# x0 without a copy in DRAM: gathered rows go by DMA into the x0 buffer, shifted tiles are loaded out of that buffer

**Profiler page.** One profiled execution on the slowest core, in us unless ns is written; L12 is line 12 of the kernel. 1 busy time (PEld: TensorE's weight loads), 2 busy tenths in 40 slices (PEclk: granted clock), 3 DMA queues, 4 the chain that ended last, 5 costly groups with the idle time before them and its releaser, 6 DMA issues.

```text
span 1137.4 us, 17481 instructions
## 1 busy us (share of the span) xinstructions
PE 1096.1 (96%) x4502; PEld 762.9 (67%) x4502; DVE 856.5 (75%) x1472; ACT 908.8 (80%) x3274; POOL 688.1 (60%) x612
## 2 busy tenths in 40 slices
PE   1899999999999999999999999999999999999999
PEld 0676666666767767676767767666666776666655
DVE  3597989897884778888887578888787577877750
ACT  1585798888986789898987689898888588889961
POOL 7888898886766357667583456858586331333230
DMA  6736433333435323433243432322343623312020
GB/s 224 202 87 156 114 87 77 87 77 85 114 96 150 82 72 77 104 77 86 76 123 91 137 86 77 86 78 75 86 122 78 168 56 86 91 32 73 1 112 0
DMA packets 53496, 107.81 MB, mean 95 GB/s; under 512 B 11505, under 2 KB 25201, under 8 KB 52498
## 3 DMA queue, kind: packets, MB, share of 16 engines
q1 hardware_dynamic: 36994, 87.71, 28.4%
q10 hardware_dynamic: 8208, 16.86, 4.7%
q0 software_dynamic: 8192, 2.11, 2.0%
HBM read 102.44 MB, written 4.20 MB: 94 GB/s over the span
## 4 chain that ended last, share of the span: by engine, by line
PE 76%; ACT 11%; issue 1%; DMA 1%; DVE 0%; ACTq 0%
PE acc L746 18%; PE y_act_ps L835 12%; PE y_act_ps L839 12%; PE y_act_ps L837 12%; ACT batch_sb L526 11%; PE y_dve_ps L835 5%; PE g_ps L807 4%; PE y_dve_ps L837 4%; PE y_dve_ps L839 4%; PE g_ps L790 3%; DMA w_sb<-in_w 1%; PE y_act_ps L868 1%; ACT g_sb L495 0%; PE acc L898 0%; PE y_dve_ps L898 0%
## 5 line engine op out<-in xcount | busy, mean ns | idle before, releaser
L526 ACT ACTIVATE batch_sb<-y_act_ps,x0t_sb 128x128 f32<-128x128 f32 x3072 | 821.7, 461 | 141.7 <-PE y_act_ps L839 132.4
L410 POOL TENSOR_TENSOR acc<-acc 128x768 f32<-128x768 f32 (+2 forms) x192 | 252.1, 1313 | 325.9 <-DVE acc L718 315.7
L692 DVE SCALAR_TENSOR_TENSOR batch_sb<-y_dve_ps,x0t_sb,batch_sb 128x128 f32<-128x128 f32 x1024 | 287.1, 342 | 194.8 <-PE y_dve_ps L839 194.6
L396 POOL DMA_INDIRECT xg<-in_table,rows_chunk x256 | 337.2, 1317 | 71.3 <-issue 64.0
L835 PE MATMUL y_act_ps<-w1h,x1h 128*128 128x512 f32 x768 | 350.4, 456 | 4.8 <-issue 1.9
L839 PE MATMUL y_act_ps<-w1h,x1l 128*128 128x512 f32 x768 | 301.4, 393 | 0.0
L837 PE MATMUL y_act_ps<-w1l,x1h 128*128 128x512 f32 x768 | 300.3, 391 | 0.0
L746 PE MATMUL acc<-z,w_sb 128*128 128x512 f32 x510 | 240.8, 592 | 3.1 <-DVE z L636 3.1
L718 DVE TENSOR_TENSOR acc<-acc,batch_sb 128x1536 f32<-128x1536 f32 x128 | 230.0, 1797 | 8.8 <-ACT batch_sb L526 1.0
L835 PEld LDWEIGHTS y_act_ps<-w1h,x1h 128*128 128x128 f32 x768 | 144.3, 188 | 78.5 <-ACT batch_sb L526 33.8
L837 PEld LDWEIGHTS y_act_ps<-w1l,x1h 128*128 128x128 f32 x768 | 144.8, 188 | 47.0 <-issue 23.9
(11 more groups left out here) (77 smaller groups left out, 595.1 us busy)
## 6 DMA issues: line engine op xcount, KB each, us to landing
xs<-x_scratch SPq DMA_DIRECT2D x256, 256.0 KB, 3.8
w_sb<-in_w ACTq DMA_DIRECT2D x52, 256.0 KB, 3.8
g_sb<-in_w SPq DMA_DIRECT2D x2, 2048.0 KB, 11.7
xg<-in_table,rows_chunk POOLq DMA_INDIRECT x256, 5.4
x_scratch<-xg SPq DMA_DIRECT2D x64, 64.0 KB
xi<-x_scratch SPq DMA_DIRECT2D x30, 128.0 KB, 2.7
xs<-x_scratch SPq DMA_DIRECT2D x30, 128.0 KB, 2.7
batch_sb<-in_w ACTq DMA_DIRECT2D x3, 1024.0 KB, 6.8
```

The costliest lines, as they stand in the source:

```text
L396: nc.gpsimd.indirect_dma_start(out=xg[:, s, j * DIM:(j + 1) * DIM], out_offset=None, in_=table, in_offset=bass.IndirectOffsetOnAxis(ap=row ...
L410: nc.gpsimd.tensor_tensor(acc[:, par, 0:width, :], acc[:, par, 0:width, :], acc[:, par, width:2 * width, :], ALU.add).then_inc(folded, 1)
L526: last = nc.scalar.activation(batch_sb[:, b, i, n * H:(n + 1) * H], y_act_ps[i][:, n * H:(n + 1) * H], ACT.Copy, scale=scale_of(par, q, f))
L692: last = nc.vector.scalar_tensor_tensor(out=slot, in0=y_dve_ps[j % 2][:, n * H:(n + 1) * H], scalar=scale_of(par, q, f), in1=slot, op0=ALU ...
```

**Starting point.**

| | us |
|---|---|
| time, median of 3 runs | 1139.93 (1137.85 to 1141.35) |
| the profiled execution, its own time | 1139.21 |
| its span in the profile | 1137.4 |
| TensorE matmul (PE) busy | 1096.1 (96%) |
| VectorE (DVE) busy | 856.5 (75%) |
| ScalarE (ACT) busy | 908.8 (80%) |
| GpSimd (POOL) busy | 688.1 (60%) |
| SyncE queue q1, share of 16 DMA engines | 28.4% |

**Task.**

```python
e = stack([tbl_f[ids[:, f]] for f in range(64)], axis=1)      # 512 x 64 x 16, called x0
x_vec, outs = e, []
for W, b in params:                                          # three layers, 128 outputs each
    z = einsum('bhd,bfd->bhfd', x_vec, e)
    z = z.reshape(B, h * f, d)
    x_vec = einsum('oc,bcd->bod', W, z) + b[None, :, None]
    outs.append(x_vec.sum(axis=2))
h = concatenate(outs + [dense_ctx], axis=1)
h = maximum(h @ W_top1 + b_top1, 0.0)
h = maximum(h @ W_top2 + b_top2, 0.0)
y = h @ W_top3
```

**Change tried.** The DRAM buffer and the stores into it are gone. Each half (128 columns by 64 fields) of a gathered slot goes by DMA from `xg` into `xi`, two times for the two copies. `xs` is loaded from `xi`, at a partition offset of the shift: one DMA for each tile and each half of the partitions, 34 a chunk instead of 18 (in each half of chunk 0 34 instead of 10). Since `xs` is read from `xi`, the columns 256 to 511 of a chunk's `xi` are loaded only when the previous chunk's last item is made, and its `xs` after `xi` has landed. The diff, cut to its core:

```diff
-        x0_dram = nc.dram_tensor("x0_scratch", (GC, 2 * FIELDS, NC), F32, kind="Internal").ap()
...
+        def xi_count(g, c):
+
+            return 128 * (GC // 2) * g + (128 * (c // 2 + 1) - (64 if c % 2 == 0 else 0))
+
...
             load_w1(0)
 
-            def store_x0(uses, s):
+            def load_xi(s, uses, par, made):
 
                 sp.wait_ge(gathered[s], slot_gathers(s, uses))
-                for m in range(2):
-                    store_half(s, m)
-
-            def store_half(s, m, rows=None):
+                load_xi_half(s, par, 0, xi_loaded[par])
+                sp.wait_ge(z_ready, made)
+                load_xi_half(s, par, 1, xi_loaded[par])
+
+            def load_xi_half(s, par, m, loaded):
+
                 for b2 in range(2):
-                    dst = rows[m][:, b2 * P:(b2 + 1) * P] if rows else x0_dram[s, :, (2 * m + b2) * P:(2 * m + b2 + 1) * P]
-                    src = xg[b2 * FIELDS:(b2 + 1) * FIELDS, s, m * P:(m + 1) * P]\
-                        .unsqueeze(1).to_broadcast([FIELDS, 2, P])
-                    sp.dma_start(dst.rearrange("(copy f) n -> f copy n", f=FIELDS), src).then_inc(x0_stored[s], 16)
-
-            x0_first = [bass.AP(x0_dram.tensor, x0_dram.offset + m * 2 * FIELDS * HALF,
-                                [[HALF, 2 * FIELDS], [1, HALF]]) for m in range(2)]
-
-            def load_xi(s, par):
-                for s2 in range(2):
-                    sp.dma_start(xi[s2 * FIELDS:(s2 + 1) * FIELDS, par, :],
-                                 x0_dram[s, 0:FIELDS, :]).then_inc(xi_loaded[par], 16)
-
-            def load_xs(s, r):
-                tiles = item_tiles(r)
-                for s2 in range(2):
-                    src = x0_dram[s, T0 * s2 + tiles[0]:T0 * s2 + tiles[0] + FIELDS, :]
-                    src = bass.AP(src.tensor, src.offset, [[NC, FIELDS], [1, len(tiles) * NC]])
-                    sp.dma_start(xs[s2 * FIELDS:(s2 + 1) * FIELDS, r % ZRING, 0:len(tiles), :]
-                                 .rearrange("p t n -> p (t n)"), src).then_inc(xs_loaded[r % ZRING], 16)
+                    cols = slice((2 * m + b2) * P, (2 * m + b2 + 1) * P)
+                    for copy in range(2):
+                        sp.dma_start(xi[copy * FIELDS:(copy + 1) * FIELDS, par, cols],
+                                     xg[b2 * FIELDS:(b2 + 1) * FIELDS, s, m * P:(m + 1) * P]).then_inc(loaded, 16)
+
+            def load_xs(par, r):
+                for n, t in enumerate(item_tiles(r)):
+                    for s2 in range(2):
+                        sp.dma_start(xs[s2 * FIELDS:(s2 + 1) * FIELDS, r % ZRING, n, :],
+                                     xi[T0 * s2 + t:T0 * s2 + t + FIELDS, par, :]).then_inc(xs_loaded[r % ZRING], 16)
 
             def load_chunk(g, c, items):
 
                 s = c % GC
                 if items[0] == 0:
-                    sp.wait_ge(x0_stored[s], 64 * g + 64 * (c // GC + 1))
-                    load_xi(s, c % 2)
+                    load_xi(s, g + c // GC + 1, c % 2, at(g, c, ITEMS, EXTRA))
+                    sp.wait_ge(xi_loaded[c % 2], xi_count(g, c))
                 for r in items:
-                    sp.wait_ge(z_ready, at(g, c, ITEMS, r - ZRING + 1 + EXTRA))
-                    load_xs(s, r)
+                    if r >= ZRING:
+                        sp.wait_ge(z_ready, at(g, c, ITEMS, r - ZRING + 1 + EXTRA))
+                    load_xs(c % 2, r)
 
             def load_half(m):
 
                 cols = slice(m * HALF, (m + 1) * HALF)
-                for s2 in range(2):
-                    sp.dma_start(xi[s2 * FIELDS:(s2 + 1) * FIELDS, 0, cols], x0_first[m][0:FIELDS, :])\
-                        .then_inc(xi_loaded[0] if m else xi_first_loaded, 16)
                 for k in range(m * HALF_ITEMS, (m + 1) * HALF_ITEMS):
-                    tiles = half_tiles(k)
                     if k >= ZRING:
                         sp.wait_ge(z_ready, k - ZRING + 1)
-                    for s2 in range(2):
-                        first = x0_first[m][T0 * s2 + tiles[0]:T0 * s2 + tiles[0] + FIELDS, :]
-                        src = bass.AP(first.tensor, first.offset, [[HALF, FIELDS], [1, len(tiles) * HALF]])
-                        sp.dma_start(xs_half[s2 * FIELDS:(s2 + 1) * FIELDS, HALF_RING[k], 0:len(tiles), :]
-                                     .rearrange("p t n -> p (t n)"), src).then_inc(xs_loaded[HALF_RING[k]], 16)
+                    for n, t in enumerate(half_tiles(k)):
+                        for s2 in range(2):
+                            sp.dma_start(xs_half[s2 * FIELDS:(s2 + 1) * FIELDS, HALF_RING[k], n, :],
+                                         xi[T0 * s2 + t:T0 * s2 + t + FIELDS, 0, cols])\
+                                .then_inc(xs_loaded[HALF_RING[k]], 16)
 
             sp.wait_ge(gathered_first, 16 * HALF_GATHERS)
-            store_half(0, 0, x0_first)
-            sp.wait_ge(x0_stored[0], 32)
+            load_xi_half(0, 0, 0, xi_first_loaded)
+            sp.wait_ge(xi_first_loaded, 64)
             load_half(0)
             load_w1(1)
             sp.dma_start(b1_sb[:], b1_row.to_broadcast([P, H])).then_inc(b1_loaded, 16)
             sp.wait_ge(gathered[0], slot_gathers(0, 1))
-            store_half(0, 1, x0_first)
-            sp.wait_ge(x0_stored[0], 64)
+            load_xi_half(0, 0, 1, xi_loaded[0])
+            sp.wait_ge(xi_loaded[0], 64)
             load_half(1)
-            store_x0(1, 1)
             load_chunk(0, 1, range(ZRING))
 
             def chunk(g, c, k):
                 if k != NCHUNK - 1:
                     load_chunk(g, c + 1, range(ZRING, ITEMS))
                 if not (k is not None and k + 2 >= NCHUNK):
-                    store_x0(g + (c + 2) // GC + 1, (c + 2) % GC)
                     load_chunk(g, c + 2, range(ZRING))
 
...
                     if k != 0:
                         pool.wait_ge(x0t_done, at(g, c, 1, 0))
-                        pool.wait_ge(x0_stored[s], 64 * g + 64 * ((c + AHEAD) // GC))
+                        pool.wait_ge(xi_loaded[(c + AHEAD - GC) % 2], xi_count(g, c + AHEAD - GC))
...
             def make_half_item(k):
 
                 if k == 0:
-                    dve.wait_ge(xi_first_loaded, 32)
+                    dve.wait_ge(xi_first_loaded, 64)
                 if k == HALF_ITEMS:
-                    dve.wait_ge(xi_loaded[0], 32)
+                    dve.wait_ge(xi_loaded[0], 64)
                 s = HALF_RING[k]
-                dve.wait_ge(xs_loaded[s], 32 * (HALF_RING[:k].count(s) + 1))
+                dve.wait_ge(xs_loaded[s], 32 * sum(len(half_tiles(i)) for i in range(k + 1) if HALF_RING[i] == s))
                 if k >= ZRING:
                     dve.wait_ge(z_used, k - ZRING + 1)
...
                 if r == 0:
-                    dve.wait_ge(xi_loaded[par], 32 * (GC // 2) * g + 32 * ((c + 1) // 2 + 1))
-                per = ITEMS // ZRING
-                extra = HALF_RING.count(r % ZRING) - per
-                dve.wait_ge(xs_loaded[r % ZRING], at(g, c, 32 * per, 32 * (per + r // ZRING + 1 + extra)))
+                    dve.wait_ge(xi_loaded[par], xi_count(g, c + 1))
+                per = sum(len(item_tiles(i)) for i in range(r % ZRING, ITEMS, ZRING))
+                here = sum(len(item_tiles(i)) for i in range(r % ZRING, r + 1, ZRING))
+                first = sum(len(half_tiles(k)) for k in range(2 * HALF_ITEMS) if HALF_RING[k] == r % ZRING)
+                dve.wait_ge(xs_loaded[r % ZRING], at(g, c, 32 * per, 32 * (here + first)))
```

More of the change, by code:

```diff
@@ L216, in cin_tower @@
         gathered_first = sem("gathered_first")
-        x0_stored = [sem(f"x0_stored_{i}") for i in range(GC)]
         xi_first_loaded = sem("xi_first_loaded")
```

**Outcome.** The kernel now needs 1.0% more time.

The changed kernel took 1156.81 us (median of 4 executions, 1150.92 to 1159.48), the kernel before 1140.64 us (1137.85 to 1147.85) in the same comparison. The ratio of the comparison is 1.0105, 95% interval 1.0061 to 1.0149 (the two medians stand at 1.014 to each other). A repeat gave 1156.34 against 1141.17 us, ratio 1.0138 (1.0111 to 1.0165). So the change makes the kernel slower by 1 to 1.5%, clear of the noise. The profiled execution is the fastest of its kernel (1150.92 us): its span is 11.5 us longer than the one before, while the medians lie some 16 us apart. Both numbers have to be explained.

The account below looks back on a forecast made before the run. The prediction took TensorE to bound the kernel (busy 1,096 of 1,137 us), with the change on the critical path in its first 40 us, where TensorE waits for z. Terms 10 + 1 + 4 + 2 = +17 gave 1157 us, range 1147 to 1170.

Parts of the forecast that it names:

- the terms for chunk 0: Chunk 0: +10 us for the first half's loads with late w1, +1 for the second half, +2 at its end.
- The pace of the first half, +8: Chunk 0, first half: 34 xs issues at 0.54 us, last item near 41.5 us against 33.3, +8 us.
- w1 late, +10 in all with the first term: Chunk 0: w1's second half issued behind xs loads, evictions from 49.5 instead of 39.5 us; +10, overlapping the 8.
- The second half, +1: Chunk 0, second half: its 34 issues add about 1 us.
- The end of chunk 0, +2: End of chunk 0: VectorE comes late where three items stand together, +2 us.
- The later chunks, +4: Later chunks: xi-to-xs chain 8.5 us against 6.3; about 0.3 us for each of 14 chunks reaches TensorE, +4 us.
- The forecast's strongest case for no loss: Chunk 0: faster SBUF transfers pay for the issues, w1 not late, about 1138 us; chances 0.03 faster, 0.03 the same.

**Why the prediction came out right, and where it did not.**

The prediction was 1157 us, slower, and the kernel took 1156.8 us against 1140.6. The main cause is the one it named: in chunk 0, which has no earlier work to hide behind, xs is filled by 34 DMAs a half instead of ten, and one queue issues them one after the other at 0.64 us. The kernel before with nothing but these 34 DMAs in place of ten took 1155.5 us against 1141.2; the changed kernel with chunk 0 alone put back took 1138.9 against 1139.7. That the sum met the median to 0.2 us is luck all the same: in the execution near the median the terms for chunk 0 were too low by 5 us together, the one for the later chunks was too high by 5, and what the clock and GpSimd did was in none of them. The steps, by the traces of two executions of the changed kernel, the fastest (1150.9 us) and one near the median (1156.0 us):

| us later than before | forecast | fastest | near the median |
|---|---|---|---|
| first eviction of ScalarE | +10 | +11.1 | +10.6 |
| from there to the second half's split of x1 | +1 | +2.0 | +3.4 |
| from there to chunk 1's split, the end of chunk 0 | +2 | +0.2 | +4.2 |
| from there to the end, the later chunks | +4 | -1.8 | -1.4 |
| sum | +17 | +11.5 | +16.8 |

- **The pace of the first half, +8: right, a little low.** The forecast was 34 issues at 0.54 us and the last item at 41.5 us. Measured were 21.62 us for the 34, 0.64 us each, and 42.95 us against 33.29, so +9.7. The 0.54 was taken from the short loads of xi; the ten loads of xs in the kernel before already had a median of 0.60. That it is the issue and not the transfer was shown by giving half of the same loads to ScalarE's queue: the last item came at 35.85 us and the time fell to 1149.9 us.
- **w1 late, +10 in all with the first term: right in place.** ScalarE's first eviction went from 39.51 to 50.57 us, +11.1. Loading w1 early on another queue left it at 50.96, because the 2 MB then delayed the first xs loads; in the trace it helped by 3.5 us further on, of which 1.6 were left at the end.
- **The second half, +1: low.** Its split of x1 went from 72.23 to 85.30 us, +13.1, so this term was 2 here, and 3.4 in the execution near the median.
- **The end of chunk 0, +2: anything between nothing and 4.** The forecast expected VectorE to be late where three items stand together. In the fastest execution nothing is lost. In the one near the median 4 us are, but for another reason: GpSimd's adds run beside two of VectorE's items, which then take 4.71 us instead of 2.35, and TensorE waits 2.6 us and goes on at half clock. Three other kernels with the 34 loads show the same in their traces.
- **The later chunks, +4: wrong.** The step that failed is that a part of VectorE's lateness reaches TensorE in every chunk. VectorE was late by about 1 us a chunk, not 2: item 0 waited 1.14 us for xs in the chunk looked at, 7.5 us after the previous item's end instead of the forecast 8.5, and there were 13 such waits, 12.5 us in all. From 130 us on TensorE never waited for an item, and from chunk 1's split of x1 to chunk 15's the changed kernel needed 922.1 us against 924.0. VectorE spends 169.5 us there waiting for TensorE, and a microsecond of lateness only shortens such a wait. The kernel with the change in the later chunks alone was not slower (ratio 0.9985, 0.9968 to 1.0002).
- **The clock: not in the sum.** TensorE now waits 14.9 us for the items of the first half instead of 7.0, and its granted clock falls to half in places; the kernel before ran at a mean of 0.996 to 1.0, the changed one at 0.988 to 0.999. At one place its cost can be read apart from the wait. At the end of chunk 0, in the execution near the median, TensorE starts on the late item 3.0 us after the matmul before it instead of 1.4, so 1.6 us go to the wait; the matmuls from that item to the next take 4.85 us instead of 3.21, so 1.6 us go to the clock. Over whole executions the two are not separated: a longer wait lengthens an execution and lowers its mean clock at once. By a fitted line the two kernels would be 12 us apart at full clock, while the medians are 15 to 16 apart. With matmuls added to keep TensorE busy in the first half, the clock stayed full up to 60 us, but it fell later and the time was 1154.0 us, not clearly less.

The forecast's strongest case for no loss, that transfers within SBUF land soon enough to pay for the issues, did not come about. The shorter way in did pay for its own four issues (first xs issue at 19.65 us against 20.06), and no more.

**What to carry to other kernels.**

Count the DMAs on one queue between a dependency and its first use: 34 of 64 KB took 21.6 us to issue whether they read DRAM or SBUF, while the DMA engines were half idle (105 GB/s; 174 from 20 to 28 us with two queues, 193 there with the large loads of the kernel before). Taking a copy out is worth little if the copy was what let one DMA fetch four tiles: where there is no earlier work to hide behind, keep the large transfers or spread the issues over an idle queue, and cost such a start-up stage by itself, since behind a busy TensorE the same change was free.

**What the runs showed of the hardware.**

- A DMA of 64 rows cost its queue 0.64 us on average in a long row of them (0.54 us was the median of the short groups that load xi in the kernel before), and the same for a source in DRAM (21.70 us for 34) and in SBUF (21.62).
- A 2 MB load issued on another queue 0.6 us before a row of small loads moved VectorE's first item from 22.9 to 28.0 us; from 22 to 24 us the DMA engines were then fully busy, at 440 GB/s.
- VectorE's products of 128x1024 took about 1.2 us each by themselves, and 2.36 us each when GpSimd's adds of 128x768 ran beside them (two in 2.35 and in 4.71 us), in the repeat of the changed kernel and in three others.
- TensorE's clock fell to half after waits for items, not always at the same places: in one execution of the changed kernel at 40 and 60 us, in another near 45 and 65 us and, after a wait of 2.6 us, near 124 us. In one execution with two queues it stood at 0.52 from 1102 to 1122 us as well, at the end of the kernel. The executions of the changed kernel spread over 10 us with their mean clock.
